# Layer norm moments of the layer 0 attentions: an accumulating residual and a squaring pass on ScalarE, finished on GpSimd

## What was changed

The residual now also sums its rows (`accum_out`). POOL makes the negative mean from the sum. ACT makes a pass with Square over the residual with that mean as bias, which sums the squares. POOL makes variance plus epsilon, the root and the shift. The three moment instructions of DVE are gone. ACT's normed pass moves behind `attended`; on POOL the mean stands ahead of `rotated` and the root and shift behind it, where they stood at the end of the turn before. In the cross-attention the pass with Square stands between `keep_k` and `keep_v`. The rounding of a weight piece is one instruction in place of two, without the clamp to -8 and 7.

```diff
+    def mean(self, pool, turn):
+        pool.wait_ge(self.y_ready, turn + self.ahead)
+        self.nc.gpsimd.tensor_scalar(self.minus_mean[:, :], self.total[:, :], -1.0 / D, 0.0, ALU.mult, ALU.add).then_inc(self.mean_ready, 1)
+
+    def squared_on_scalar(self, act, turn):
+        act.wait_ge(self.mean_ready, turn)
+        self.wait_for_copy(act, turn)
+        self.nc.scalar.activation(self.xn(turn), self.y[:, :], ACT.Square, bias=self.minus_mean[:, :], accum_out=self.squares[:, :]
+                                  ).then_inc(self.squared, 1)
+
+    def root_and_shift_of_squares(self, pool, turn, m_half):
+        pool.wait_ge(self.squared, turn)
+        self.nc.gpsimd.tensor_scalar(self.ve[:, :], self.squares[:, :], 1.0 / D, EPS, ALU.mult, ALU.add).then_inc(self.ve_ready, 1)
+        self.root(pool, turn, m_half)
+        pool.wait_ge(self.rstd_ready, turn)
+        self.nc.gpsimd.tensor_tensor(self.shift[:, :], self.minus_mean[:, :], self.rstd[:, :], ALU.mult).then_inc(self.shift_ready, 1)
...
-        self.nc.vector.tensor_scalar(flat, flat, MAGIC, MAGIC + 7.0, ALU.add, ALU.min).then_inc(self.step, 1)
-        dve.wait_ge(self.step, n * self.STEPS + 5)
-        self.nc.vector.tensor_scalar(flat, flat, MAGIC - 8.0, MAGIC, ALU.max, ALU.subtract).then_inc(self.step, 1)
+        self.nc.vector.tensor_scalar(flat, flat, MAGIC, MAGIC, ALU.add, ALU.subtract).then_inc(self.step, 1)
...
 # ScalarE, self-attention
                     if real(t - 1):
                         keep_probs(t - 1)
                     if real(t - 2):
-                        norm.normed_on_scalar(act, t - 2)
+                        norm.squared_on_scalar(act, t - 2)
                     if split_piece(t) is not None:
                         blocks.keep(act, split_piece(t), place())
                     if real(t + 2):
                         hold_values(t + 2)
                     if real(t - 1):
                         attended(t - 1)
+                    if real(t - 2):
+                        norm.normed_on_scalar(act, t - 2)
                     if real(t + 3) and t + 3 > 1:
                         x_part(t + 3)
...
 # ScalarE, cross-attention
                     if cross.real(t + 2):
                         keep_k(t + 2)
+                    if cross.real(t - 2):
+                        if t - 2 > 2:
+                            act.wait_ge(cross.ends_ready, t - 4)
+                        norm.squared_on_scalar(act, NT + t - 2)
                     if cross.real(t):
                         keep_v(t)
...
 # VectorE
                     if real(t - 1):
                         residual(t - 1)
-                        norm.moments(dve, t - 1)
...
                     if cross.real(t - 2):
                         cross_residual(t - 2)
-                        norm.moments(dve, NT + t - 2)
...
 # GpSimd, self-attention
                 for t in TURNS[:-1]:
+                    if real(t - 2):
+                        norm.mean(pool, t - 2)
                     if real(t + 2):
                         rotated(t + 2)
+                    if real(t - 2):
+                        norm.root_and_shift_of_squares(pool, t - 2, m_half)
                     if real(t):
                         normalised(t)
...
-                    if real(t - 1):
-                        norm.root_and_shift(pool, t - 1, m_half)
...
 # GpSimd, cross-attention
                     if cross.real(t - 2):
-                        norm.root_and_shift(pool, NT + t - 2, m_half)
+                        norm.mean(pool, NT + t - 2)
+                        norm.root_and_shift_of_squares(pool, NT + t - 2, m_half)
```

More of the change, by code:

```diff
@@ L110, in __init__ @@
         self.shift = s.sb("shift", [P, 1])
+        self.total = s.sb("total", [P, 1])
+        self.minus_mean = s.sb("minus_mean", [P, 1])
+        self.squares = s.sb("squares", [P, 1])
+        self.mean_ready = s.sem("mean_ready")
+        self.squared = s.sem("squared")
         self.shift_ready = s.sem("shift_ready")
@@ L237 @@
     BLK = 32
-    STEPS = 6
+    STEPS = 5
     NAME = "blocks"
@@ L1218, in _ @@
                 keep_probs(NT)
+                norm.squared_on_scalar(act, NT - 1)
+                attended(NT)
                 norm.normed_on_scalar(act, NT - 1)
-                attended(NT)
                 cross_exps(1, 0)
                 cross_exps(1, 1)
+                norm.squared_on_scalar(act, NT)
                 for t in cross.TURNS[2:]:
@@ L1241, in _ @@
                     if cross.real(t - 2):
-                        if t - 2 > 2:
-                            act.wait_ge(cross.ends_ready, t - 4)
                         norm.normed_on_scalar(act, NT + t - 2)
@@ L1302, in residual @@
                     nc.vector.scalar_tensor_tensor(norm.y[:, :], bank("y", turn).rearrange("p c n -> p (c n)"), SPLIT ** -2,
-                                                   xt[:, turn % XR, :], ALU.mult, ALU.add).then_inc(norm.y_ready, 1)
+                                                   xt[:, turn % XR, :], ALU.mult, ALU.add, accum_out=norm.total[:, :]).then_inc(norm.y_ready, 1)
                 def cross_softmax_a(turn, g):
@@ L1336, in cross_residual @@
                     dve.wait_ge(norm.xn_ready, NT + turn - 1)
-                    nc.vector.scalar_tensor_tensor(norm.y[:, :], cross.bank("y", turn), cross.bias[:, 3:4], xt[:, (NT + turn) % XR, :], ALU.add, ALU.add
-                                                   ).then_inc(norm.y_ready, 1)
+                    nc.vector.scalar_tensor_tensor(norm.y[:, :], cross.bank("y", turn), cross.bias[:, 3:4], xt[:, (NT + turn) % XR, :], ALU.add, ALU.add,
+                                                   accum_out=norm.total[:, :]).then_inc(norm.y_ready, 1)
                 def ends(turn):
@@ L1400, in _ @@
                 residual(NT)
-                norm.moments(dve, NT)
                 cross_softmax_b(1)
@@ L1423, in _ @@
                         own_heads(t - 1, 1)
-                norm.end(dve, 2 * NT)
                 dve.wait_ge(cross.ends_ready, NT)
@@ L1469, in _ @@
                         blocks.low(pool, split_piece(t - 1))
-                    if real(t - 1):
-                        norm.root_and_shift(pool, t - 1, m_half)
-                norm.root_and_shift(pool, NT, m_half)
+                norm.mean(pool, NT - 1)
+                norm.root_and_shift_of_squares(pool, NT - 1, m_half)
+                norm.mean(pool, NT)
+                norm.root_and_shift_of_squares(pool, NT, m_half)
                 cross_normalised(1)
```

## What the kernel has to compute

```python
def _layernorm(x, axis=-1, eps=1e-05):
    m = jnp.mean(x, axis=axis, keepdims=True)
    v = jnp.var(x, axis=axis, keepdims=True)
    return (x - m) / jnp.sqrt(v + eps)

x = _layernorm(x + _L0_attn_ref(x, ...), axis=-1)          # x: (32, 64, 512)
x = _layernorm(x + _L0_xattn_ref(x, ctx_4096, ...), axis=-1)

def block_qdq_weight(w, block=32, bits=4):
    out_f, in_f = w.shape
    wb = w.reshape(out_f, in_f // block, block)
    qmax = 2 ** (bits - 1) - 1
    scale = jnp.maximum(jnp.max(jnp.abs(wb), axis=-1, keepdims=True) / qmax, 1e-12)
    wq = jnp.clip(jnp.round(wb / scale), -qmax - 1, qmax) * scale
    ...
```

## The kernel as it stood

| | |
|---|---|
| time, median of 3 runs | 1300.58 us (1290.72 to 1371.35) |
| the profiled execution: span of the slowest core | 1297.4 us |
| spans of the 8 cores | 1273.4 to 1297.4 us |
| busy share of the span: PE, DVE, ACT, POOL | 83%, 76%, 51%, 29% |
| residual of self-attention, DVE L1302, x16 | 69.3 to 297.4 us, median 683 ns |
| residual of cross-attention, DVE L1337, x16 | 338.3 to 603.6 us, median 741 ns |
| moments on DVE, L137, L139, L141 | 695, 182, 154 ns each |
| root and shift on POOL, L157, L163 | 552, 264 ns each |
| normed rows on ACT, L170, x32 | median 817 ns |
| rounding of a weight piece on DVE, L332 and L334 (self) | 694 ns each |
| copies of the values on ACT, L1101, 4 a turn | 295 ns each |
| rescaling on POOL of the probabilities, L1450 | 3622 ns each |

### Profiler output for the unedited kernel

The page is one execution under the profiler, slowest core; times in us unless marked ns, Lnnn a source line. Parts: engine busy times, 40 slices in busy tenths (PEclk is TensorE's granted clock), DMA queues, the critical chain, the costliest instruction groups (busy, mean ns, idle before and its releaser), DMA issues. The chain is left out here.

```text
span 1297.4 us, 34332 instructions; the slowest of 8 cores (1273.4 to 1297.4 us)
## 1 busy us (share of the span) xinstructions
PE 1071.7 (83%) x14970; PEld 677.4 (52%) x14970; DVE 989.5 (76%) x1465; ACT 655.7 (51%) x964; POOL 381.7 (29%) x301
## 2 busy tenths in 40 slices
PE   5789999988999889993899999976628997956577
PEld 3456666655666666662444444434415665624464
DVE  3998888846788788875776479989973696979764
ACT  2555555565565566542222279879932553423221
POOL 1465555532324433442000022214620011114420
PEclk9898888888889899876799999996758997977589
DMA  6111111130122211101210033262428368411100
GB/s 150 50 51 50 51 50 34 49 101 19 48 74 67 74 58 44 37 19 50 58 41 9 1 106 96 93 185 97 154 58 240 101 200 224 136 27 53 53 11 17
DMA packets 55441, 98.50 MB, mean 76 GB/s; under 512 B 14492, under 2 KB 17660, under 8 KB 53916
## 3 DMA queue, kind: packets, MB, share of 16 engines
q1 hardware_dynamic: 55292, 96.31, 25.3%
HBM read 75.58 MB, written 20.71 MB: 74 GB/s over the span
## 5 line engine op out<-in xcount | busy, mean ns | idle before, releaser
L1836 PE MATMUL f0g_ps_w<-f0x_xqT,f0u_wgu 128*128 128x512 f16 (+1 forms) x1056 | 233.3, 381 | 6.1 <-ACT f0g_up L1898 4.7
L1836 PEld LDWEIGHTS f0g_ps_w<-f0x_xqT,f0u_wgu 128*128 128x128 f16 (+1 forms) x1056 | 105.6, 101 | 129.1 <-ACT f0g_up L1898 7.7
L1457 POOL TENSOR_TENSOR a_pr<-a_pr,a_cross_rs 128x1024 f32<-128x1024 f32 x32 | 60.5, 1910 | 152.2 <-DVE a_cross_rs L1322 152.2
L2115 POOL TENSOR_SCALAR f_inner<-f0g_gate_count,f0g_gate_par 128x512 f32<-128x512 uint16 (+1 forms) x44 | 33.7, 767 | 216.0 <-ACT f0g_gate_count L1888 216.0
L1154 ACT ACTIVATE a_pr<-a_sc 128x1024 f32<-128x1024 f32 x32 | 33.8, 1058 | 108.2 <-DVE a_sc L1312 108.0
L941 PEld LDWEIGHTS a_ps_s<-a_kp,a_full 32*64 32x64 f32 x4096 | 73.6, 148 | 26.4 <-issue 26.2
L941 PE MATMUL a_ps_s<-a_kp,a_full 32*64 32x32 f32 x4096 | 78.6, 231 | 8.6 <-issue 8.6
L825 PE MATMUL a_ps_qkv<-a_w_all,f0w_wd 128*128 128x256 f16 (+1 forms) x384 | 79.6, 368 | 7.1 <-DVE f0w_wd L57 7.1
L1308 DVE TENSOR_REDUCE a_cross_mx<-a_ps_s 128x32 f32<-128x1024 f32 x32 | 39.1, 1222 | 45.7 <-PE a_ps_s L941 45.6
L1877 ACT ACTIVATE f_inner<-f0g_ps_w 128x512 f32<-128x512 f32 (+1 forms) x44 | 26.2, 597 | 90.9 <-PE f0g_ps_w L1836 90.9
L2001 DVE TENSOR_REDUCE f0g_gate_ends<-f_inner 128x1 f32<-128x512 f32 (+1 forms) x44 | 30.1, 684 | 46.0 <-ACT f_inner L1877 45.8
(11 more groups left out here) (338 smaller groups left out, 2688.1 us busy)
## 6 DMA issues: line engine op xcount, KB each, us to landing
up_scratch<-f0g_up SPq DMA_DIRECT2D x40, 256.0 KB, 2.8
f0x_xqT<-up_scratch SPq DMA_DIRECT2D x10, 1024.0 KB, 4.8
x_after<-a_xn SPq DMA_DIRECT2D x32, 256.0 KB, 2.2
h_stage<-in_latent_q SPq DMA_DIRECT2D x8, 1024.0 KB, 9.0
h_stage<-in_latent_o SPq DMA_DIRECT2D x8, 1024.0 KB, 8.5
a_xt<-in_x SPq DMA_DIRECT2D x16, 256.0 KB, 3.5
a_xt<-x_after SPq DMA_DIRECT2D x16, 256.0 KB, 2.8
f0u_xg<-x_after SPq DMA_DIRECT2D x16, 256.0 KB, 2.9
```

The costliest lines, as they stand in the source:

```text
L1457: nc.gpsimd.tensor_tensor(part, part, cross.per_row(cross.rs, g).unsqueeze(2).broadcast_to([P, 2 * cross.SLOTS, cross.SPAN]), ALU.mult).th ...
L1836: mm = pe.matmul(ps_w[0:r, bank, :], wgu[:, a, m, c, it * P:it * P + r], xqT[:, g, b, c, :], start=(c, a, b) == products[0], stop=(c, a, b ...
```

## Measured

New time over old: 1.0269, so slower.

The kernel became slower: 1336.2 us (median of 4 runs) against 1299.84 us in the same sessions, a ratio of 1.0269 with a 95% interval of 1.0219 to 1.032. Here and in the table of experiments a median is over all runs, but the ratio leaves out those runs in which the cores of a die ran at a lower clock and longer, such as one of 1371.35 us before and one of 1395.26 us after.

What follows compares the result with a forecast made beforehand. It took PE as nearly full in the self-attention and ACT's order as what counts: 1.0 to 2.3 us a turn over 15 turns, say 23 us, plus 0 to +5 us in the cross-attention, gave 1324 us, range 1300 to 1346.

Steps and rivals of the forecast that it cites:

- The chain: Self-attention: POOL's late shift delays ACT's normed pass, x split and copy of the queries; PE's output product slips by 3.1 us.
- a delay of 2.4 to 3.1 us a turn: Self-attention: PE's output product slips by 3.1 us a turn, 2.4 us in turns with a weight piece.
- a better clock: Self-attention: a PE that rests more runs at 1.00 instead of 0.81, shrinking 10 us of products by 1 to 2 us.
- The relief of DVE: Self-attention: 1.03 us of moments a turn and 0.69 us for each weight piece off DVE buy little; PE is nearly full.
- The cross-attention: DVE loses 1.03 us of 17.7 a turn, the Square pass puts 0.8 us ahead of ACT's copies: 0 to +5 us.
- strongest rival: Both attentions: POOL wait hidden, DVE's relief gives 1 us in 32 turns and the rounding, about 1268 us; over 2% faster: 0.06.

## Afterwards

### Why the prediction was right, and where its sizes were off

**The main cause.** The kernel became slower because of one wait in the self-attention, made by the order of the instructions and not by the added work. On ACT the normed pass of the self-attention had been put ahead of the split of the next x tile; on POOL the shift that it needs had been put behind the addition of the rotation, which waits for DVE. So in the 150 us from 100 to 250 ACT stood still for 20.2 us ahead of the normed pass, DVE waited 32.3 us for ACT's halves of the splits, and PE 22.7 us for DVE. The same order put alone into the kernel before, with the old moments, took the 15 turns between the first and the last residual of the self-attention from 224.7 to 254.6 us; the whole change took them to 255.8. With the change whole but the normed pass moved behind the copies of queries and keys they took 206.6 us, and with the root and shift moved ahead of the addition instead, 212.0 us.

**The chain.** The prediction forecast slower, by this path: POOL's late shift holds up ACT's x split, that holds up ACT's copy of the queries, and PE's output product, which shares a bank with the queries, waits for the copy. The trace shows the path: in one turn of the kernel after, the copy of the queries ends at 227.58 us and the product starts at 227.72. What the prediction did not name is that PE already stands still a step earlier, at its turn of the keys, whose bank held the turned x tile until DVE had taken its low half: 22.7 us of waits there, and 4.3 us behind them at the output product. The copy of the queries is the wait that ends last.

**The size.** The prediction counted a delay of 2.4 to 3.1 us a turn, less 1 to 2 us by which a better clock would shorten PE's products. It put what is left at 1.0 to 2.3 us a turn, or 15 to 35 us, and took 23 us. (The terms give 0.4 to 2.1 us, or 6 to 32 us.) Measured were 2.07 us a turn, 31.1 us, and 1336.2 us in place of 1324.

The delay was sized rightly. Before, the output product started 3.55 us after POOL had started the addition of the rotation (201.87 to 205.42 us), after the change 6.47 us (221.25 to 227.72): 2.9 us more. Over 12 turns the mean rose from 3.76 to 6.25 us on the slowest cores, 2.5 us more. The term that was mis-sized is the products. These are the windows of the 15 turns, on the slowest core before and on the slowest after: length, busy time of PE, its weight loads, DVE, ACT and POOL, granted clock, DMA share, GB/s.

```profile
69.30:297.40 228.10, 211.80 (x2965) 136.82 (x2964) 185.27 (x226) 132.12 (x199) 113.47 (x93) 0.84 0.19 55
```

```profile
69.10:326.90 257.80, 210.46 (x2965) 130.00 (x2964) 168.24 (x190) 144.55 (x229) 118.06 (x123) 0.88 0.16 48
```

PE's busy time fell by 1.3 us, where the prediction had 15 to 30 us of shorter products, and its idle time grew from 16.3 to 47.3 us. So the shorter products that were to take 15 to 30 us off the delay did not come, and the forecast of 23 us was too low; its range held because the delay was right. The prediction had a PE that rests more run at a granted clock of 1.00. Shorter windows of the kernel after, inside three turns, say otherwise for the output product behind the wait:

```profile
133.00:135.00 2.00, 0.00 (x0) 0.00 (x0) 0.79 (x2) 1.97 (x6) 2.00 (x1) 1.00 0.23 87
136.10:138.70 2.60, 2.60 (x13) 1.18 (x13) 2.56 (x2) 0.66 (x2) 0.32 (x1) 1.00 0.00 0
...
206.10:208.50 2.40, 0.01 (x1) 0.00 (x0) 0.81 (x2) 2.10 (x6) 2.36 (x2) 1.00 0.19 73
209.50:211.50 2.00, 1.97 (x5) 0.72 (x6) 1.97 (x2) 0.75 (x2) 0.40 (x1) 0.50 0.00 0
...
213.70:219.50 5.80, 5.80 (x45) 4.06 (x46) 4.05 (x8) 4.63 (x5) 0.19 (x1) 1.00 0.16 45
...
224.00:226.70 2.70, 0.00 (x0) 0.00 (x1) 0.81 (x2) 2.10 (x6) 2.62 (x3) 0.95 0.17 65
227.70:230.00 2.30, 2.28 (x6) 0.89 (x7) 2.27 (x2) 0.74 (x2) 0.40 (x1) 0.50 0.00 0
```

In the two later turns PE stands still, 0.01 us busy in 2.40 and 0.00 in 2.70, and behind the rest its clock is at 0.50, the lower of the two levels (1.2 GHz), where it had been at 1.00 or 0.95; at 213.70, with PE at work since 209.53, it is at 1.00 again. It is not so in every turn: behind the rest from 133 us on the product ran at 1.00. The groups of the page show what the clock costs and gives. First the kernel before, then the kernel after: the projection, x384, and the output product, x192; busy us, mean ns.

```profile
L825 PE MATMUL a_ps_qkv<-a_w_all,f0w_wd 128*128 128x256 f16 (+1 forms) x384 | 79.6, 368 | 7.1 <-DVE f0w_wd L57 7.1
...
L899 PE MATMUL a_ps_r<-a_w_all,f0w_wd 128*128 128x512 f16 x192 | 49.6, 414 | 6.4 <-ACT f0w_wd L1074 6.4
```

```profile
L848 PE MATMUL a_ps_qkv<-a_w_all,f0w_wd 128*128 128x256 f16 (+1 forms) x384 | 71.7, 341 | 7.3 <-DVE f0w_wd L57 7.3
...
L922 PE MATMUL a_ps_r<-a_w_all,f0w_wd 128*128 128x512 f16 x192 | 64.5, 506 | 8.7 <-ACT f0w_wd L1097 8.7
```

The projections gained 7.9 us and the output products lost 14.9, together 7.0 us slower; PE's other work in this stage gained somewhat more than these two lost, as the 1.3 us say. (The page of before is that of a core at 0.81 from 100 us on, so the comparison favours the kernel after: on a core of the kernel before with a clock of 1.00 from 100 to 200 us, PE was busy for 191.7 us in the 15 turns.) The Trainium skill, "TensorE: Matmul & The Clock Gate", Part 1 (the HAM clock gate), says that the throttled state is the default and that activity releases it; the windows from 206 us on agree, 0.50 behind the wait and 1.00 after work.

**The relief of DVE.** The prediction held that the work taken off DVE buys little in the self-attention, because PE is nearly full there. With the wait in place it bought nothing: 255.8 us, against 254.6 with the order alone. With the wait removed it bought much: 18.1 us, from 224.7 to 206.6 us, with the change otherwise whole. Of these the one-instruction rounding brought 11.8 us, in a kernel whose self-attention had no other change (212.9 us), though it takes only 4.2 us off DVE in these turns; why it gives more stays open. The rest, 6.3 us, is the difference of two runs and came with the moments off DVE and the normed pass behind the copies, which no run took apart. So PE alone did not bound the kernel there. The prediction had read PE as nearly full from a busy time of 48.5 of 50 us on a core at a clock of 0.81. From 100 to 150 us, where such a core has 48.5 as well, another core of the same execution ran at 1.00 with PE busy for 44.7 us and DVE for 45.1, and its 15 turns were hardly shorter: the four cores at 0.81 took 225.3 to 228.1 us for them, the four at 1.00 221.0 to 224.1.

**The cross-attention.** The prediction put 0 to +5 us on it. Its 15 turns take 267.2 us before, 270.1 in the changed kernel and 268.5 or 268.6 in the three other kernels with the new pass there, while the kernel with the order alone changed in the self-attention, which leaves this stage as it was, has 268.1. With cores of one execution up to 13.5 us apart, no effect can be seen. DVE's saved 1.03 us a turn turn up as waiting: for scores it waits 37.6 us from 400 to 590 us in the kernel after and 21.3 us in the kernel before, each on its slowest core. Whether the relief is worth nothing there, or is offset by ACT's new pass, no run takes apart.

**The other side.** The prediction's strongest rival was that the wait stays hidden and DVE's relief sets the pace in both attentions, for about 1268 us. (That is 1300.6 less 1 us in each of 32 turns; the gain of the rounding, which it names too, is not in the sum.) The change with ACT's normed pass moved behind the copies gave 1282.54 us, ratio 0.9879 (0.9842 to 0.9916) to the kernel before. The rival was right about the self-attention, 18 us against its 16 and the rounding, once the wait was gone, and wrong about the cross-attention, from which it took another 16 us.

### What to carry to other kernels

Before a pass is put into an engine's program, ask what it waits for and who needs the instruction behind it: in an engine that works in order, a 0.8 us pass with a late operand delays everything after it by the wait, here 2 us a turn, more than the 1.03 us of moments that the change takes off DVE. A result that is needed late belongs behind the copies that other engines wait for; moving one instruction turned a loss of 2.7% into a gain of 1.2%. And where the cores of one execution are granted different clocks, look at a second core before an engine is called the bound.

### What the runs showed of the hardware

The same stretch of the kernel before ran at different granted clocks on cores of one die. Windows of all cores, 100 to 150 us, core 1 and core 2:

```profile
core 1: us, PE busy (x) PEld busy (x) DVE busy (x) ACT busy (x) POOL busy (x), PEclk, DMA share, GB/s
100.00:150.00 50.00, 44.68 (x685) 29.79 (x683) 45.12 (x58) 30.12 (x44) 27.49 (x23) 1.00 0.20 59
...
core 2: us, PE busy (x) PEld busy (x) DVE busy (x) ACT busy (x) POOL busy (x), PEclk, DMA share, GB/s
100.00:150.00 50.00, 48.53 (x601) 30.55 (x600) 44.01 (x53) 28.84 (x43) 27.21 (x22) 0.81 0.20 56
```

Cores 2 to 5 stood at 0.81 for these 50 us, cores 0, 1, 6 and 7 at 1.00. The Trainium skill, "TensorE: Matmul & The Clock Gate", Part 1, under "Seeing it yourself", describes a rate of 13/16 that a limiter gives to a whole die; 13/16 is the 0.81 of these rows, but here only two cores of each die show it, and the measurement decides. In the changed kernel with the normed pass moved back, and in the one with the cross-attention's half and the rounding alone, all cores stood at 1.00 in this stretch. That can be only a small part of the rounding's 11.8 us in the self-attention: the four cores of the kernel before that stood at 1.00 took 223.7 us (median) for the 15 turns, the four at 0.81 225.6, and with the rounding alone it was 212.9.

On the slowest core of the kernel after, PE waited 2.42 us in one turn and 3.21 us in the next, and the products behind these waits, at a clock of 0.50 for most or all of their time, took 4.34 and 5.28 us in place of 2.75 us at 1.00. A wait of the same length does not always do so: behind one of 2.40 us, the product at 136.04 us ran at 1.00 and took 2.75 us.
